# A fused attention and expert kernel: the order of ScalarE's turn, and GpSimd's small instructions, w1 pieces and sum of x and bias moved or merged

### What is the reference?

```python
x = x + conv(_ln_c(x))                   # 8 images of 16 x 16 positions, 256 channels
    # q, k, v = linear(x); attention along the rows and along the columns of the image,
    # scores minus distance^2 / (2 sigma^2), softmax; out = linear(row part + column part)
t = x as 2048 tokens
t = t + moe(_ln_t(t))
    # logits = t @ wg; top-1 of 8 experts, each takes its first 256 tokens (capacity)
    # eo = relu(tokens @ w1[e]) @ w2[e]  (256 -> 1024 -> 256); times the gate's probability
```

### What was edited?

- ScalarE's turn: the normalisation of x for image i + 2 stands after the copy of the query instead of before the transposed probabilities.
- Setup: for the first five images VectorE makes minus_mean and var_eps (two instructions), which GpSimd made before; for the last three images GpSimd still does.
- GpSimd writes the mean and token columns of a row with one instruction instead of two, from a tile that holds both.
- The running sum of choices is kept for both halves of an image apart: one instruction on GpSimd instead of two, and one more 16-column matmul in TensorE's counts.
- w1 pieces 0, 1, 2, 3 on GpSimd stand in turns 4, 5, 6, 6 instead of 3, 4, 5, 6.
- The sum of x and bias of image i waits for the choice of image i - 2.

```diff
--- before.py
+++ after.py
@@ -48,9 +48,11 @@
 MW = VW + E
 NOWHERE = 2 * N
 X_GROUPS = tuple((2 * i, 2 * i + 2) for i in range(B))
+SETUP_GROUPS = 5
 WARM_UP, WARM_WAIT, WARM_TAIL = 10, 9, 6
 EARLY = B - 2
 W1_TURNS = (3, 4, 5, 6)
+W1_LOW = {4: (0,), 5: (1,), 6: (2, 3)}
 OFF = 1e30
 
 
@@ -163,7 +165,9 @@
         x_sb = sl_sb[:, 0:NT * D].rearrange("p (t d) -> p t d", t=NT)
         stats = sb("stats", [P, NT, 6])
         mean_var = sb("mean_var", [P, NT, 2])
-        var_eps, minus_mean, rstd, nmr, std = (sb(n, [P, NT]) for n in ("var_eps", "minus_mean", "rstd", "nmr", "std"))
+        var_eps, rstd, nmr, std = (sb(n, [P, NT]) for n in ("var_eps", "rstd", "nmr", "std"))
+        mean_token = sb("mean_token", [P, NT, 2])
+        minus_mean = mean_token[:, :, 0]
         xn = sb("xn", [P, 2, D])
         vx = sb("vx", [P, 4 * (MW + VW)])
         xb = [vx[:, 4 * MW + 2 * VW * j:4 * MW + 2 * VW * (j + 1)].rearrange("p (t r) -> p t r", t=2) for j in range(2)]
@@ -184,7 +188,7 @@
         ranked = sb("ranked", [P, 2, E])
         chosen_wide = [sb(f"chosen{j}", [P, 3, E], bf16) for j in range(2)]
         chosen = [c[:, 1:3, :] for c in chosen_wide]
-        before = [sb(f"before{j}", [P, E], bf16) for j in range(2)]
+        before = [sb(f"before{j}", [P, 2, E], bf16) for j in range(2)]
         counted, loc = sb("counted", [P, 2, E]), sb("loc", [P, 2])
         place_of = [sb(f"place_of{j}", [P, 2]) for j in range(2)]
         slot = [sb(f"slot{j}", [P, 2], i32) for j in range(2)]
@@ -433,8 +437,9 @@
             def first_rstd(g):
                 a, b = X_GROUPS[g]
                 pool.wait_ge(var_ready, 2 * (g + 1))
-                norm.mark(nc.gpsimd.tensor_scalar(var_eps[:, a:b], mean_var[:, a:b, 1], 1.0, EPS_C, ALU.mult, ALU.add))
-                norm.done(nc.gpsimd.tensor_scalar(minus_mean[:, a:b], mean_var[:, a:b, 0], -1.0, 0.0, ALU.mult, ALU.add))
+                if g >= SETUP_GROUPS:
+                    norm.mark(nc.gpsimd.tensor_scalar(var_eps[:, a:b], mean_var[:, a:b, 1], 1.0, EPS_C, ALU.mult, ALU.add))
+                    norm.done(nc.gpsimd.tensor_scalar(minus_mean[:, a:b], mean_var[:, a:b, 0], -1.0, 0.0, ALU.mult, ALU.add))
                 nc.gpsimd.tensor_tensor(rstd[:, a:b], var_eps[:, a:b], minus_half[:, a:b], ALU.pow).then_inc(rstd_ready, 1)
                 pool.wait_ge(rstd_ready, g + 1)
                 nc.gpsimd.tensor_tensor(nmr[:, a:b], minus_mean[:, a:b], rstd[:, a:b], ALU.mult).then_inc(nmr_ready, 1)
@@ -474,14 +479,14 @@
                 pool.wait_ge(std_ready, x_group(i) + 1)
                 wait(pool, x2_ready, 2 * (i - 1))
                 pre.mark(nc.gpsimd.tensor_tensor(own, v_sb[j][:, :, VW:MW], std[:, tiles(i)].unsqueeze(2).to_broadcast([P, 2, E]), ALU.mult))
-                nc.gpsimd.tensor_tensor(xb[j][:, :, COL_MEAN], minus_mean[:, tiles(i)], ow[:, E:E + 1].to_broadcast([P, 2]), ALU.add)
-                nc.gpsimd.tensor_copy(xb[j][:, :, COL_TOK], token[:, tiles(i)])
+                nc.gpsimd.tensor_tensor(xb[j][:, :, COL_MEAN:VW], mean_token[:, tiles(i), :], ow[:, None, E:EXTRA].to_broadcast([P, 2, 2]), ALU.add)
                 pre.done()
                 nc.gpsimd.tensor_tensor(own, own, ow[:, None, 0:E].to_broadcast([P, 2, E]), ALU.add).then_inc(pre_ready, 1)
 
             def x_and_bias(i):
 
                 pool.wait_ge(xT_high_ready, min(i + 2, B))
+                wait(pool, chosen_ready, i - 1)
                 wait(pool, x2_ready, 2 * (i - 1))
                 nc.gpsimd.tensor_tensor(xb[i % 2][:, :, 0:D], x_sb[:, tiles(i), :],
                                         obias[:, None, :].to_broadcast([P, 2, D]), ALU.add).then_inc(xb_ready, 1)
@@ -509,14 +514,14 @@
                 pool.wait_ge(count_made, i + 1)
                 c, b = chosen[i % 2], before[(i + 1) % 2]
                 if i == 0:
-                    nc.gpsimd.tensor_tensor(b[:, :], c[:, 0, :], c[:, 1, :], ALU.add).then_inc(before_ready, 1)
-                    return
-                pre.done(nc.gpsimd.tensor_tensor(b[:, :], before[i % 2][:, :], c[:, 0, :], ALU.add))
-                nc.gpsimd.tensor_tensor(b[:, :], b[:, :], c[:, 1, :], ALU.add).then_inc(before_ready, 1)
+                    nc.gpsimd.tensor_copy(b[:, :, :], c).then_inc(before_ready, 1)
+                else:
+                    nc.gpsimd.tensor_tensor(b[:, :, :], before[i % 2][:, :, :], c, ALU.add).then_inc(before_ready, 1)
 
             pool.wait_ge(b_ready, 1)
             x_and_bias(0)
             pool.wait_ge(token_in, 16)
+            pre.done(nc.gpsimd.tensor_copy(mean_token[:, :, 1], token[:, :]))
             pre_residual(0)
             first_w1_low(2)
             pool.wait_ge(u_ready, 4)
@@ -527,8 +532,8 @@
             for i in range(2, B):
                 pre_residual(i - 1)
                 x_and_bias(i)
-                if i in W1_TURNS:
-                    second_w1_low(i - W1_TURNS[0])
+                for n in W1_LOW.get(i, ()):
+                    second_w1_low(n)
                 scatter_rows(i - 2)
                 sum_marks(i - 2)
                 if i + 3 < B:
@@ -698,7 +703,8 @@
                         nc.tensor.matmul(ps_count, ones[:, :], old[:, 1 + t:2 + t, :].to_broadcast([P, 2, E]), start=False, stop=False)
                 if i > 1:
                     pe.wait_ge(before_ready, i - 1)
-                    nc.tensor.matmul(ps_count, ones[:, :], before[1 - i % 2][:, :].unsqueeze(1).to_broadcast([P, 2, E]), start=False, stop=False)
+                    for t in range(2):
+                        nc.tensor.matmul(ps_count, ones[:, :], before[1 - i % 2][:, t:t + 1, :].to_broadcast([P, 2, E]), start=False, stop=False)
                 nc.tensor.matmul(ps_count, upper, new[:, 1:3, :], start=False, stop=True).then_inc(count_made, 1)
 
             def fold_logits():
@@ -980,11 +986,11 @@
             values(0)
             for i in range(1, B - 1):
                 transposed_x(i + 1)
-                if i + 2 < B:
-                    normalised_x(i + 2)
                 transposed_prob(i - 1)
                 exponentials(i)
                 query(i + 1)
+                if i + 2 < B:
+                    normalised_x(i + 2)
                 if i + 1 in W1_TURNS:
                     second_w1_high(i + 1 - W1_TURNS[0])
                 if i == B - 2:
@@ -1110,7 +1116,15 @@
                     setup.mark(nc.vector.bn_stats(stats[:, i, :], x_sb[:, i, :]))
                 setup.done()
                 for i in range(a, b):
-                    nc.vector.bn_aggr(mean_var[:, i, :], stats[:, i, :]).then_inc(var_ready, 1)
+                    aggregate = nc.vector.bn_aggr(mean_var[:, i, :], stats[:, i, :])
+                    if g < SETUP_GROUPS:
+                        setup.mark(aggregate)
+                    else:
+                        aggregate.then_inc(var_ready, 1)
+                if g < SETUP_GROUPS:
+                    setup.done()
+                    nc.vector.tensor_scalar(minus_mean[:, a:b], mean_var[:, a:b, 0], -1.0, None, ALU.mult).then_inc(var_ready, 1)
+                    nc.vector.tensor_scalar(var_eps[:, a:b], mean_var[:, a:b, 1], EPS_C, None, ALU.add).then_inc(var_ready, 1)
 
             def low_part(low, exact, high):
                 return nc.vector.tensor_tensor(low, exact, high.bitcast(f32), ALU.subtract)
```

### Where does the old version spend its time?

The page is one execution under the profiler, slowest core; times in us unless marked ns, Lnnn a source line. Parts: engine busy times, 40 slices in busy tenths (PEclk is TensorE's granted clock), DMA queues, the critical chain, the costliest instruction groups (busy, mean ns, idle before and its releaser), DMA issues.

```text
span 188.1 us, 3939 instructions
## 1 busy us (share of the span) xinstructions
PE 176.8 (94%) x1370; PEld 170.0 (90%) x1370; DVE 142.9 (76%) x384; ACT 112.4 (60%) x273; POOL 123.5 (66%) x175
## 2 busy tenths in 40 slices
PE   7999999989999899979899899999999999999980
PEld 7998999989898798869899899999999999999970
DVE  0586759898796979755767879999698996997820
ACT  3257995767858487432659795791874935845000
POOL 4387465798988857628249778748367495368652
PEclk9999999999999999999999999999999999999996
DMA  4897996621121214659199639049193294701010
GB/s 170 231 370 235 288 242 237 255 94 58 56 83 61 88 51 132 257 149 307 31 311 366 252 103 371 29 100 376 57 308 138 68 333 156 215 13 44 3 68 28
DMA packets 23860, 31.66 MB, mean 168 GB/s; under 512 B 2728, under 2 KB 20649, under 8 KB 23840
## 3 DMA queue, kind: packets, MB, share of 16 engines
q1 hardware_dynamic: 21264, 26.32, 43.1%
q0 software_dynamic: 1616, 4.24, 6.4%
q10 hardware_dynamic: 960, 0.85, 1.4%
HBM read 23.02 MB, written 8.55 MB: 168 GB/s over the span
## 4 chain that ended last, share of the span: by engine, by line
PE 68%; DVE 13%; ACT 7%; issue 5%; DMA 4%; POOLq 1%; POOL 0%; DVEq 0%; ACTq 0%; SPq 0%
PE banks_v L614 7%; PE banks_v L615 7%; PE banks_v L621 6%; PE bank_pT L621 4%; PE bank_pT L614 4%; PE bank_pT L615 4%; PE bank_xT L731 4%; PE bank_q L621 3%; PE bank_q L614 3%; PE bank_q L615 3%; PE bank_s L621 3%; PE bank_s L615 3%; PE bank_s L614 3%; DMA slots<-row,slot 3%; DVE qT_low L1125 2%
## 5 line engine op out<-in xcount | busy, mean ns | idle before, releaser
L955 ACT ACTIVATE w_high<-w_in_sb 128x1024 fp32r<-128x1024 f32 x22 | 22.9, 1055 | 6.2 <-DMA w_in_sb<-in_L_ffn_w 6.2
L571 POOL DMA_INDIRECT out<-y,goal x16 | 17.1, 1068 | 11.4 <-issue 6.0
L553 POOL TENSOR_TENSOR w_low<-w_in_sb,w_high 128x1024 fp32r<-128x1024 f32 x7 | 16.8, 2412 | 10.2 <-ACT w_high L955 10.2
L553 POOL TENSOR_TENSOR w_low<-vx,w_high 128x1024 fp32r<-128x1024 f32 x8 | 20.1, 2532 | 4.8 <-ACT w_high L955 4.8
L493 POOL DMA_INDIRECT slots<-row,slot x14 | 14.3, 1022 | 10.8 <-DVE slot L1237 4.1
L1324 DVE TENSOR_TENSOR w_low<-w_in_sb,w_high 128x1024 fp32r<-128x1024 f32 x12 | 15.3, 1279 | 5.9 <-ACT w_high L955 5.9
L686 PE MATMUL banks_o<-vx,pT 128*128 128x266 f32 x64 | 16.5, 398 | 1.6 <-ACT pT L921 1.3
L614 PE MATMUL banks_v<-w_high,h_high 128*128 128x256 f32 x64 | 16.3, 291 | 0.5 <-issue 0.5
L615 PE MATMUL banks_v<-w_high,h_low 128*128 128x256 f32 x64 | 15.8, 283 | 0.0
L686 PEld LDWEIGHTS banks_o<-vx,pT 128*128 128x128 f32 x64 | 11.4, 189 | 3.7 <-ACT pT L921 1.6
L1053 ACT ACTIVATE h_high<-bank_xT 128x512 fp32r<-128x512 f32 x8 | 4.7, 593 | 16.8 <-PE bank_xT L621 16.8
(11 more groups left out here) (239 smaller groups left out, 659.3 us busy)
## 6 DMA issues: line engine op xcount, KB each, us to landing
w_in_sb<-in_L_ffn_w SPq DMA_DIRECT2D x12, 1024.0 KB, 7.4
vx<-in_L_ffn_w SPq DMA_DIRECT2D x4, 1024.0 KB, 5.6
sl<-slots SPq DMA_DIRECT2D x9, 266.0 KB, 4.4
slots<-empty SPq DMA_DIRECT2D x8, 266.0 KB, 4.7
sl<-in_x SPq DMA_DIRECT2D x8, 256.0 KB, 7.4
out<-row SPq DMA_DIRECT2D x7, 256.0 KB, 2.3
table_in<-in_tables SPq DMA_DIRECT2D x1, 292.0 KB, 6.7
w_in_sb<-in_L_conv_Wk SPq DMA_DIRECT2D x1, 256.0 KB, 3.5
```

The costliest lines, as they stand in the source:

```text
L553: step = nc.gpsimd.tensor_tensor(w2_low[e % 2][:, half, :], w2_raw[e % 2][:, half, :], w2_high[e % 2][:, half, :].bitcast(f32), ALU.subtract)
L571: nc.gpsimd.indirect_dma_start(out_rows, bass.IndirectOffsetOnAxis(ap=goal[j][:, c:c + 1].bitcast(u32), axis=0), y[j][:, c, :], None, boun ...
L955: nc.scalar.activation(high[e % 2][:, half, :], raw[:, half, :], ACT.Copy).then_inc(ready, 1)
```

### What were the times without the change?

| | before |
|---|---|
| median of three runs | 189.29 us (189.07 to 189.89) |
| profiled execution, its own time | 190.0 us |
| its span | 188.1 us |
| mean granted TensorE clock | 0.991 |
| busy, share of the span | PE 94%, VectorE (DVE) 76%, GpSimd (POOL) 66%, ScalarE (ACT) 60% |
| chain that ended last | PE 68%, DVE 13%, ACT 7%, issue 5%, DMA 4% |

### What was expected?

The prediction took GpSimd, VectorE and ScalarE to pace each other in a ring in attention; savings of 1.4 to 2.6 us plus most of 0.79 us summed to 2.2 to 3.4, taken as 2.6: 186.7 us, range 185.6 to 188.2.

### What happened to the run time?

The kernel needs nearly the same time, 0.47% less.

| | before | changed |
|---|---|---|
| median of 20 executions each | 189.20 us | 188.56 us |
| ratio to before | | 0.9953, 95% interval 0.9937 to 0.997 |
| profiled execution, its own time | 190.0 us | 187.44 us |
| its span | 188.1 us | 185.5 us |
| mean granted TensorE clock | 0.991 | 0.991 |

The change makes the kernel about 0.9 us faster by the ratio (189.20 x 0.0047); the two medians are 0.64 us apart. That is a third of the 2.6 us that were forecast or less, and the time lies above the range. The two profiled executions lie 2.6 us apart, almost three times as far as the repeated executions do, so the traces have to be read by stage.

What follows compares the result with a forecast made beforehand.

Steps and rivals of the forecast that it cites:

- ScalarE's normalisation of x: Attention turns for images 3, 4 and 5: taking it out of the engines' ring saves 0.46 to 0.86 us each, 1.4 to 2.6 us.
- The normalisation did not come too late: Attention stage, a way to lose the gain: the late normalisation arrives after TensorE wants to transpose, giving back 2.6 us.
- the move of the w1 pieces: Attention stage, GpSimd: takes one w1 piece out of the turn for image 3; no separate size given.
- the terms of the forecast: Attention stage: turns 3, 4 and 5 save 1.4 to 2.6 us; turn 6 returns most of 0.79 us.
- The floor of a turn: Attention stage: TensorE's turn while it was the limit, 7.04 us; the distance to it, 0.86 us, caps each turn's saving.
- The added wait of the sum for the choice: Turn 6: holding GpSimd's sum until the choice is made returns most of TensorE's 0.79 us wait for xT_low.
- the 190.3 us that the forecast named: Whole kernel: the end time if late normalisation or delayed scatters gave the 2.6 us back; slower had chance 0.05.
- The counterargument of the forecast: Turn 6: the held-back sum delays GpSimd's scatters, behind two w1 pieces, giving back 2.6 us; slower had chance 0.05.
- let the expert stage move forward whole: Expert stage: it starts from the last rows of attention and should move forward whole; no separate size given.

### Why was the prediction wrong: the direction held, the size did not?

**What was right.** In the attention stage each engine runs one turn per image. The forecast said that ScalarE's normalisation of x, standing 1.54 us for a factor from GpSimd (nmr) ahead of work that others needed, stretched turns 3 to 5 to 7.9 us, and that moving it behind the copy of the query would give back 0.46 to 0.86 us a turn. The wait vanished, and in the traces turns 3 and 4 fell from 7.97 and 7.90 us to 7.26 and 7.31 us. That move alone, in the kernel before, gave a ratio of 0.995 (0.9906 to 0.9993), as much as the whole change with 0.9953 (0.9937 to 0.997). The normalisation did not come too late for TensorE: in turn 4 it ended at 51.10 us, and TensorE began the transpose at 51.75 us.

**The step that failed.** The forecast booked the move of the w1 pieces (GpSimd's low parts of the weights of expert 1) as a gain, one piece fewer in turn 3, and put their new places in turns 4 to 6 at no cost. The move cost about 1.7 us. Turn 5, which was to save like turns 3 and 4, grew from 7.91 to 8.08 us. In turn 6, where most of 0.79 us was to come back from a choice of expert on VectorE that the sum of x and bias on GpSimd had held for 1.30 us, 0.37 us did (from the transpose that opens turn 6 to the scatter of image 5 it took 13.44 us, now 13.07 us). So the terms of the forecast measured 0.71, 0.59, -0.17 and 0.37 us, a sum of 1.50 us and not 2.2 to 3.4 us. With the pieces put back into turns 3 to 6 and the rest of the change in place, the same terms measured 0.70, 0.59, 0.45 and 0.63 us, a sum of 2.37 us.

Three smaller steps were off as well. The floor of a turn is nearer 7.3 us than 7.04 us: turns 3 to 5 took 7.27 to 7.30 us even with the pieces cut short. The added wait of the sum for the choice was not what freed the choice, as far as is shown. In turn 6 GpSimd did not stand idle ahead of the sum; VectorE had come 1.01 us earlier to the choice (61.65 against 62.66 us), GpSimd only 0.45 us earlier to the sum (62.20 against 62.65 us), and with ScalarE's order alone, without that wait, the choice took 0.21 us. And losing the forecast gain of 2.6 us would have ended at 189.3 us, not at the 190.3 us that the forecast named.

**The main cause.** In their new places the w1 pieces on GpSimd held up small instructions of VectorE. The slot instruction, which computes where the rows of an image go and is 0.16 us of work, lasted 1.12 and 1.28 us in turns 4 and 5 and ended with the piece, and the ratio instruction of turn 6, which weighs the two parts of the attention, lasted 0.78 instead of 0.16 us behind the second of two pieces. After the hold of turn 4 VectorE made the low part of the next x at 54.44 us (53.53 us with the pieces cut short), and TensorE waited for it. With a piece taken out of turn 3, GpSimd reached its long sum and the piece behind it about 0.8 us earlier in turn 4 (sum at 47.53 us; at 48.32 us with the pieces put back), and the piece had begun when slot came. In the kernel before, slot came during the sum and slipped in ahead of the piece. GpSimd gained nothing from being early: its scatter of turn 4, the indirect DMA that sends the rows there, waited for the slot and began at 50.93 us, against 50.99 us with the pieces put back. Two changes to the kernel show it. With the pieces cut to 8 columns of 512 (expert 1 without most of its low part), the slot instruction took 0.16 us in turns 4 and 5, turn 5 took 7.30 us, and the ratio to the kernel before was 0.9876 (0.9816 to 0.9935, four executions). With the pieces merely put back into turns 3 to 6, all work kept, slot took 0.47 and 0.60 us, turn 5 took 7.46 us, and beside the changed kernel on one chip it measured 0.9849 (0.9807 to 0.9891) against 0.9943 (0.9907 to 0.9978): moving the pieces costs about 1.7 us. Without that one part the changed kernel took 186.98 and 186.44 us, 2.2 and 2.8 us less than the kernel before on the same chips: about what was forecast for the whole. What is shown is the cost of the move and the holds that came with it. The traces place only 0.8 us of the 1.7 us in the attention stage; where the rest arises stays open.

**The counterargument of the forecast** named the two pieces that now stand in turn 6, but as a delay of GpSimd's scatter. The scatter of that turn was not late by itself; the harm went through VectorE, which the forecast did not look at although the trace of before had the same effect in it: the choice of 1.30 us was held by the same kind of overlap, and was read as a single event that the new wait would remove.

**Traces against medians.** The forecast also let the expert stage move forward whole. The first traced executions of the two kernels differ by 2.56 us, the repeated ones by 0.9 us. Up to the scatter of image 5 the gain repeats (1.43 us between the first traces, 1.14 us between the second). At the first matmul of expert 0 it is 2.17 and 1.98 us, as the kernel before stood about 0.5 us there for the slots to load and the changed kernel did not. That scatter's landing took 4.72 and 5.17 us in the two traces of before and 4.2, 3.63 and 3.75 us in three of the changed kernel. Behind it a second transfer varies: the stage of expert 0 took 13.36, 13.90 and 14.42 us in those three, by how late the second weights of expert 1 (w2, a load of 1 MB) landed (6.8, 8.1 and 8.6 us after issue), and 13.36 and 13.35 us in the two of before (6.7 and 6.2 us). So in two of three traces the expert stage gave back 0.5 and 1.1 us of the gain. Whether an earlier attention stage makes that load land later was not tested. Over all ten traces the stage took 13.9 us or more only where expert 0 began before 82.6 us, but in four others that began as early it took 13.22 to 13.43 us. The last expert took 17.9 and 18.3 us in the two traces of before and 17.5, 17.5 and 17.7 us in the three of the changed kernel; why is open.

### What carries over to other kernels?

Work taken off an engine that is not the bottleneck also moves what it runs later; before moving it, look at which small VectorE instructions with two SBUF inputs fall into the new place of a long GpSimd instruction, because each can be held for the whole of it. What it costs depends on how much of the long instruction is left when the small one comes. A small instruction that lasts ten times its usual time and ends with an instruction of GpSimd is the mark of it in a timeline, and a case of it in the old trace is a mechanism to price, not an accident. Time a change's parts one by one: here ScalarE's order alone took 0.9 us off the kernel before (189.14 to 188.22 us), the full change without the moved pieces 2.2 us on the same chip (186.98 us), and moving the pieces took 1.7 us away again.

### What did the runs show of the hardware?

- A VectorE instruction on two columns with two SBUF inputs lasted 1.28 us when it started 0.01 us after a GpSimd tensor_tensor of 1.28 us, and 0.16 us when the latter was cut to 8 columns. A one-input reduce took its 0.17 us across two such GpSimd instructions, and a multiply that reads PSUM took 0.17 and 0.18 us during the sums of turns 5 and 4.
- A one-input cast of two columns lasted 2.33 us instead of 0.17 us and ended within 0.02 us of a GpSimd tensor_tensor on 1024 columns.
- Two w1 pieces back to back held the ratio instruction only behind the second: slot, which came at 64.32 us during the first, got in between the two and ended at 64.73 us.
- The same 1 MB load took from 6.1 to 8.6 us to land over ten executions of six variants of the kernel.
